# Quantising the second feed-forward's rows inside attention, and mixing on VectorE

### Which function is being tuned?

```python
x = x + 0.5 * ffn(layernorm(x))
x = x + attn(layernorm(x))
x = x + 0.5 * ffn(layernorm(x))

def ffn(x):                       # w_gate, w_up: 352 x 128, w_down: 128 x 352
    h = silu(fp4_linear(x, w_gate)) * fp4_linear(x, w_up)
    return fp4_linear(h, w_down)

def fp4_linear(x, w):             # both sides rounded in blocks of 16
    return einsum('bsk,nk->bsn', fp4_quant_dequant(x), fp4_quant_dequant(w))

def attn(x):
    q, k, v = x @ W_q, x @ W_k, x @ W_v
    scores = where(causal_mask, -inf, einsum('bqd,bkd->bqk', q, k) / sqrt(128))
    return einsum('bqk,bkd->bqd', softmax(scores), v)
```

### What does the change do?

A set of input rows is quantised for sequences 0 to 4 by pieces inside the attention steps 1 to 8, into a buffer `late_xq` of its own for every sequence; for sequences 5, 6 and 7 the same work stands in the steps 0 to 5 of the second feed-forward, each spread over two steps. Before, rows 0 to 3 were quantised between the last attention steps and the first feed-forward steps, and rows 4 to 7 one a step. In attention, ScalarE copies the transposed probabilities of tiles 1 and 2 (VectorE those of 0 and 3), ScalarE normalises the feed-forward's rows, and VectorE scales the mixed rows and adds them to `resid` in one operation a tile, in place of a scaling on ScalarE and an addition on GpSimd. `xn` becomes double. The load of the exponential table by hand is dropped. The hardware loops of attention and of the second feed-forward are written out.

```diff
             attend(0, 0, (1, 2, 3))
-            attend(1, 1, (0,))
-            weights("table for attention")
-            attend(1, 1, (1, 2))
+            attend(1, 1, (0, 1, 2))
             first(B + 1, B + 1, True, (2,))
             attend(1, 1, (3,))
-            loop(eng, attend, 2, B - 3, 2)
-
-            last_rows(0, "statistics")
-            attend(B - 2, B - 2, (0,))
-            last_rows(0, "normalise")
-            attend(B - 2, B - 2, (1,))
-            last_rows(0, "scales")
-            last_rows(1, "statistics")
-            last_rows(0, "rounding")
-            attend(B - 2, B - 2, (2, 3))
-            last_rows(0, "grid")
-            last_rows(1, "normalise")
-            attend(B - 1, B - 1, (0, 1))
-            last_rows(1, "scales")
-            attend(B - 1, B - 1, (2,))
+            steps(attend, 2, B - 3)
+
+            attend(B - 2, B - 2, (0, 1, 2, 3))
+            attend(B - 1, B - 1, (0,))
             last_rows(0, "transpose")
+            attend(B - 1, B - 1, (1, 2))
+            last_rows(1, "transpose")
             attend(B - 1, B - 1, (3,))
-            last_rows(2, "statistics")
-            attend(B, B, (0,))
-            last_rows(1, "rounding")
-            last_rows(2, "normalise")
-            attend(B, B, (1,))
-            last_rows(1, "grid")
             weights("table for feed-forward")
-            last_rows(2, "scales")
-            last_rows(3, "statistics")
-            attend(B, B, (2,))
+            attend(B, B, (0, 1, 2))
             last(0, 0, False, (0,))
-            last_rows(2, "rounding")
+            attend(B, B, (3,))
             last(0, 0, False, (1, 2))
-            last(1, 1, False, (0,))
-            last_rows(3, "normalise")
-            last(1, 1, False, (1,))
-            attend(B, B, (3,))
-            last_rows(2, "grid")
-            last(1, 1, False, (2,))
-            loop(eng, last, 2, B - 3, 2)
-            steps(last, B - 2, B + 1)
+            steps(last, 1, B + 1)
 
...
+        def ahead(m):
+            return 0 <= m < AHEAD
+
+        def rows_to_scale(base, b, k, new_rows):
+            if base == 0:
+                return (b + 1, (k + 1) % 2) if new_rows and seq(k + 1) else None
+            m = AHEAD + (k - 1) // 2
+            return (m, m % 2) if k >= 1 and k % 2 == 1 and m < B else None
+
+        def rows_to_normalise(base, b, k, new_rows):
+            if base == 0:
+                return (b + 2, k % 2) if new_rows and seq(k + 2) else None
+            m = AHEAD + k // 2
+            return (m, m % 2) if k >= 0 and k % 2 == 0 and m < B else None
...
+                        if x1 and not start:
+                            x_add_magic(base + x1[0])
                         if x2:
-                            inv_std(ffn_norm, g + 2, False)
+                            inv_std(ffn_norm, base + x2[0], False)
                         if pair(2 * k - 2):
                             h_rescale(2 * g - 2, 0, start and k == 1)
                     if 2 in parts:
                         if x1:
-                            x_rescale(g + 1, (k + 1) % 2, False)
+                            if start:
+                                pool.wait_ge(s_xT, x1[0] - 1)
+                            x_rescale(base + x1[0], xq[:, x1[1], :, :] if start
+                                      else late_xq[:, bass.ds(x1[0] * T, T), :])
                         if pair(2 * k):
                             h_quotient(2 * g, 0)
                 return step
 
             def att_step(b, k, parts=range(T)):
+                if ahead(k - 2) and 0 in parts:
+                    inv_std(ffn_norm, B + b - 2, False)
+                if ahead(k - 4) and 1 in parts:
+                    x_add_magic(B + b - 4)
                 if seq(k + 2) and 1 in parts:
                     inv_std(att_norm, b + 2, k == -2)
-                if seq(k + 2) and 3 in parts:
+                if seq(k + 2) and 2 in parts:
                     if k >= -1:
                         pool.wait_ge(s_anT, b + 2)
-                    normalise(att_norm, b + 2, b + 2, b + 2)
-                if seq(k - 1) and 3 in parts:
-                    pool.wait_ge(s_mixed, b)
-                    g.tensor_tensor(tiles(b - 1), tiles(b - 1), mixed[:, :, :], ALU.add).then_inc(s_att, 1)
+                    an_normalise(b + 2)
+                if ahead(k - 3) and 3 in parts:
+                    pool.wait_ge(s_xsum, B + b - 3)
+                    x_quotient(B + b - 3, (k - 3) % 2)
+                if ahead(k - 4) and 3 in parts:
+                    x_rescale(B + b - 4, late_xq[:, bass.ds((b - 4) * T, T), :])
 
...
+            def x_normalise(n, b, par, some=range(T)):
+                act.wait_ge(ffn_norm.s_rstd, 2 * n + 2)
+                for t in some:
+                    last = s.activation(xn[:, par, t, :], resid[:, bass.ds(b * T + t, 1), :], ACT.Identity,
+                                        bias=ffn_norm.nmean_rstd[:, t:t + 1], scale=ffn_norm.rstd[:, t:t + 1])
+                if some[-1] == T - 1:
+                    last.then_inc(ffn_norm.s_rows, 1)
 
...
+            def probs_copy(n, i, first):
+                act.wait_ge(s_pT, n + 1)
+                if not first:
+                    act.wait_ge(s_o, n - 1)
+                w = (i + 1) * P
+                s.activation(probsT[:, i % 2, 0:w], b_u[:, i % 2, 0:w], ACT.Copy).then_inc(s_pTc_act, 1)
 
...
-                    if i == 2 and seq(k - 1):
-                        par = (k - 1) % 2
-                        act.wait_ge(s_o, 4 * b)
-                        act.wait_ge(s_rinv, b)
-                        act.wait_ge(s_att, b - 1)
-                        for t in range(T):
-                            last = s.activation(mixed[:, t, :], b_g[:, par, t * P:(t + 1) * P], ACT.Copy,
-                                                scale=rinv[:, par, t:t + 1])
-                        last.then_inc(s_mixed, 1)
+                    if i in (2, 3) and seq(k):
+                        probs_copy(n - 1, i - 1, k == 0 and i == 2)
+                    if i == 0 and ahead(k - 4):
+                        x_scales(B + b - 4)
+                        x_square(B + b - 4)
+                        x_round_number(B + b - 4, 3 + b - 3)
+                    if i == 1 and ahead(k - 2):
+                        act.wait_ge(s_xv, B + b - 3)
+                        x_normalise(B + b - 2, b - 2, k % 2, (0, 1))
+                    if i == 2 and ahead(k - 2):
+                        x_normalise(B + b - 2, b - 2, k % 2, (2, 3))
 
...
-            def probs_copy(n, i, start):
+            def probs_copy(n, i, first):
                 dve.wait_ge(s_pT, n + 1)
-                if not start:
+                if not first:
                     dve.wait_ge(s_o, n - 1)
                 w = (i + 1) * P
-                v.tensor_copy(probsT[:, i % 2, 0:w], b_u[:, i % 2, 0:w]).then_inc(s_pTc, 1)
+                v.tensor_copy(probsT[:, i % 2, 0:w], b_u[:, i % 2, 0:w]).then_inc(s_pTc_dve, 1)
+
+            def add_mixed(b, par):
+
+                dve.wait_ge(s_o, 4 * b + 4)
+                dve.wait_ge(s_rinv, b + 1)
+                for t in range(T):
+                    row = resid[:, bass.ds(b * T + t, 1), :].rearrange("p t d -> p (t d)")
+                    last = v.scalar_tensor_tensor(row, b_g[:, par, t * P:(t + 1) * P], rinv[:, par, t:t + 1], row,
+                                                  ALU.mult, ALU.add)
+                last.then_inc(s_att, 1)
 
             def att_step(b, k, parts=range(T)):
                 for i in parts:
                     n = 4 * b + i
+                    if i == 0 and ahead(k - 2):
+                        dve.wait_ge(ffn_norm.s_stats, B + b - 1)
+                    if i == 3 and ahead(k - 1):
+                        dve.wait_ge(s_att, b)
+                        dve.wait_ge(ffn_norm.s_rstd, 2 * (B + b - 1))
                     if seq(k):
                         dve.wait_ge(s_sc, n + 1)
                         if k > 0:
@@ -966,10 +994,12 @@
                                         negate=True).then_inc(s_nmax, 1)
                     elif i == 1 and seq(k + 2):
                         dve.wait_ge(att_norm.s_stats, b + 3)
+                    if i == 0 and ahead(k - 2):
+                        mean_variance(ffn_norm)
                     if i == 0 and seq(k - 1):
                         probs_copy(n - 1, 3, False)
-                    elif i > 0 and seq(k):
-                        probs_copy(n - 1, i - 1, k == 0 and i <= 2)
+                    elif i == 1 and seq(k):
+                        probs_copy(n - 1, 0, k == 0)
                     if i == 0 and seq(k + 2):
                         dve.wait_ge(s_ffn, b + 3)
                         moments(att_norm, b + 2, b + 2, k == -2)
@@ -979,27 +1009,36 @@
                         par = (k - 1) % 2
                         dve.wait_ge(s_exp, 4 * b)
                         if k >= 3:
-                            dve.wait_ge(s_mixed, b - 2)
```

(98 more changed lines are left out.)

119 lines of the change are left out of this document (54 added, 65 removed).

### What does the profiler show before the change?

One profiled execution on the slowest core, in us unless ns is written; L12 is line 12 of the kernel. 1 busy time (PEld: TensorE's weight loads), 2 busy tenths in 40 slices (PEclk: granted clock), 3 DMA queues, 4 the chain that ended last, 5 costly groups with the idle time before them and its releaser, 6 DMA issues. The chain is left out here.

```text
span 288.1 us, 5651 instructions
## 1 busy us (share of the span) xinstructions
PE 245.2 (85%) x1487; PEld 189.1 (66%) x1487; DVE 221.4 (77%) x549; ACT 181.9 (63%) x417; POOL 212.9 (74%) x283
## 2 busy tenths in 40 slices
PE   0038899999999899999999996976799999999995
PEld 0024557777767769877877784753477678778784
DVE  2986989999999966446655657659999999989670
ACT  2546576777786565756655556385667867775562
POOL 5778598977979786646555597698979779787561
PEclk9999999999999999999999998899999999999999
DMA  6800000000000000000000000000001011011012
GB/s 161 233 0 1 1 1 2 0 1 0 0 0 2 1 0 2 0 2 2 0 3 0 0 0 0 3 0 0 0 3 39 0 36 36 0 39 36 2 45 66
DMA packets 7388, 5.19 MB, mean 18 GB/s; under 512 B 262, under 2 KB 6598, under 8 KB 7366
## 3 DMA queue, kind: packets, MB, share of 16 engines
q1 hardware_dynamic: 7366, 4.93, 6.2%
HBM read 2.83 MB, written 2.10 MB: 17 GB/s over the span
## 5 line engine op out<-in xcount | busy, mean ns | idle before, releaser
L1097 PE MATMUL b_d<-wdT,hqT 128*128 128x128 f32 (+1 forms) x384 | 54.0, 276 | 0.3 <-ACT hqT L644 0.2
L1060 PE MATMUL b_g<-wguT,xqT 128*128 128x352 f32 x128 | 47.6, 495 | 6.5 <-ACT hqT L644 3.7
L492 POOL TENSOR_TENSOR hq<-h_ngrid,h_nscale 128x352 f32<-128x352 f32 x64 | 49.9, 800 | 4.0 <-DVE h_ngrid L893 3.7
L481 POOL TENSOR_TENSOR h_v<-hid,h_inv 128x704 f32<-128x704 f32 x32 | 44.4, 1387 | 10.1 <-DVE h_inv L864 9.4
L1097 PEld LDWEIGHTS b_d<-wdT,hqT 128*128 128x128 f32 (+1 forms) x384 | 47.9, 191 | 1.2 <-ACT hqT L644 1.0
L1068 PE MATMUL b_u<-wguT,xqT 128*128 128x352 f32 x128 | 45.2, 477 | 2.1 <-DVE hid L842 2.1
L1060 PEld LDWEIGHTS b_g<-wguT,xqT 128*128 128x128 f32 x128 | 22.8, 198 | 19.6 <-ACT hqT L644 6.5
L644 ACT ACTIVATE hqT<-b_g 128x384 f32<-128x384 f32 x64 | 28.0, 488 | 11.7 <-PE b_g L1081 11.7
L1068 PEld LDWEIGHTS b_u<-wguT,xqT 128*128 128x128 f32 x128 | 24.1, 198 | 15.4 <-DVE hid L842 3.6
L954 DVE COPY probsT<-b_u 128x128 f32<-128x128 f32 (+3 forms) x32 | 15.6, 488 | 24.0 <-PE b_u L1144 24.0
L842 DVE TENSOR_TENSOR hid<-sg,b_u 128x704 f32<-128x704 f32 x32 | 27.3, 854 | 7.7 <-PE b_u L1068 7.7
(11 more groups left out here) (105 smaller groups left out, 489.8 us busy)
## 6 DMA issues: line engine op xcount, KB each, us to landing
out<-resid SPq DMA_DIRECT2D x8, 256.0 KB, 2.3
resid<-L_attn_x SPq DMA_DIRECT2D x2, 256.0 KB, 4.2
w_gate_raw<-L_ffn_w_gate SPq DMA_DIRECT2D x1, 176.0 KB
w_up_raw<-L_ffn_w_up SPq DMA_DIRECT2D x1, 176.0 KB
w_down_raw<-L_ffn_w_down SPq DMA_DIRECT2D x1, 176.0 KB, 5.5
qkv_raw<-L_attn_W_q SPq DMA_DIRECT2D x1, 64.0 KB, 8.3
qkv_raw<-L_attn_W_k SPq DMA_DIRECT2D x1, 64.0 KB, 3.3
qkv_raw<-L_attn_W_v SPq DMA_DIRECT2D x1, 64.0 KB, 3.7
```

The source lines that it names most:

```text
L481: g.tensor_tensor(h_v4[:, j, :].rearrange("p (n k) -> p n k", k=BLOCK), hid[:, j, :, :].rearrange("p t (n k) -> p (t n) k", k=BLOCK), h_in ...
L492: g.tensor_tensor(hq[:, j, t, 0:F].rearrange("p (n k) -> p n k", k=BLOCK), h_ngrid[:, j, t * F:(t + 1) * F].rearrange("p (n k) -> p n k", ...
L1060: last = t_.matmul(b_g[:, t, 0:F], xqT[:, par, c * P:(c + 1) * P], wguT[:, 0, :], start=True, stop=True)
L1097: last = t_.matmul(at, hqT[0:r, t, c * P:(c + 1) * P], wdT[0:r, c, :], start=False, stop=(c == FC - 1))
```

### How long did it take before?

| | |
|---|---|
| median of 3 executions | 289.08 us (288.81 to 289.11) |
| the profiled execution | 289.92 us, its span 288.1 us, granted clock 0.993 |
| TensorE (PE) busy | 245.2 us, 85% |
| VectorE (DVE) busy | 221.4 us, 77% |
| GpSimd (POOL) busy | 212.9 us, 74% |
| ScalarE (ACT) busy | 181.9 us, 63% |
| PE busy in 40:60, 60:80, 80:100 (first feed-forward) | 18.25, 19.09, 18.84 us of 20 |
| PE busy in 170:180, 180:190, 200:210 | 7.31, 8.31, 8.20 us of 10 |
| PE busy in 280:288.1 | 4.62 us of 8.1 |
| maxima taken by DVE in 134.4:168 (33.6 us) | 17, so four in about 7.9 us |

### What was expected?

The prediction took TensorE to bound the kernel almost everywhere from the middle of attention on, except a gap between attention and the second feed-forward. Its terms summed as 289.1 - 5 - 2 + 3 = 285 us, range 279.5 to 290.5.

### Faster or slower?

The kernel now needs 1.6% less time.

The changed kernel takes 284.66 us (median of 4 runs, 283.94 to 285.16) against 289.10 us: the ratio is 0.9843, with a 95% interval of 0.9817 to 0.9870. The profiled execution took 283.94 us, its span is 282.1 us, against 288.1 us before. The two spans differ by 6.0 us where the medians differ by 4.4. The start accounts for 2.1 us of the 6.0: the first addition of residual rows on TensorE began at 42.21 us in the trace of before and at 40.15 us in that of after. The load of the down weights took 5.5 us from issue to landing before and 4.4 after, and a group of four gate products took 2.71 us before (at 27.87) and 1.45 after (at 26.91), with a granted clock of 1.00 in both. Behind that point the traces differ by 3.9 us, so some 0.5 us of the difference of the medians isn't placed.

The account below looks back on a forecast made before the run.

Parts of the forecast that it names:

- the gap between attention and the second feed-forward: Over 170:210 TensorE idles 9.3 us; with rows 0 to 4 ready, about 5 us go, an estimated 4 us of pipeline filling stays.
- the steady part of the second feed-forward: VectorE loses most of its row work there; TensorE's gaps, about 1 us in 20, shrink, some 2 us in all.
- loaded attention steps: Row work added to attention steps, 3.65 us on VectorE, 3.55 on ScalarE, 5.0 on GpSimd in a full one; 3 us charged.
- The sum of durations: In two or three attention steps VectorE about 8.5 us, ScalarE 8.2, GpSimd 8.6, all over TensorE's 7.9.
- The second reason: In attention, longer queues delay maxima and copies that TensorE waits for; part of the 3 us charged.
- a little load moved: In attention, mixing takes 1.35 us off GpSimd, 1.5 off ScalarE; ScalarE gets two copies of about 0.5, VectorE four 0.26 additions.
- The way it could have ended slower: In-order queues delay maxima, exponentials and copies in five loaded attention steps: 9 us lost against 7 gained; chance of slower 0.21.

### Why was the prediction right, and where its sizes were off?

It forecast 285.0 us from three terms: 5 us off the gap between attention and the second feed-forward, 2 us off the steady part of the second feed-forward, 3 us lost in loaded attention steps. Measured: 284.66 us against 289.10. The direction and the two largest terms were right; that the sum fits to 0.3 us is in part luck, as the steady part gave 1 us less than forecast and two gains that were not forecast gave 1.0 us together. In the traces, behind the start, the difference is made up of 5.0 us from the last attention step and the gap behind it, 1.0 us from the steady part and 1.0 us from the two small gains, less 3.1 us of price in attention: 3.9 us.

**The main cause.** The input rows of the first sequences were made in one chain between the pieces of the last attention steps, and the in-order queues of VectorE and ScalarE passed its waits on to attention: before the change the last attention step took 11.52 us where the others take 7.98, with 2.69 us in which TensorE stood, and the way from there to the first finished rows of the second feed-forward took 38.90 us. Afterwards the two take 8.89 and 36.51 us, together 5.0 us less. That term was right in its size, but not all of it has the reason that was given, that the second feed-forward finds its rows ready. With the new division between the engines alone, and the last addition put ahead of the row work, the two stretches were already 2.2 us shorter (9.97 and 38.27 us), and the kernel took 286.57 us, 2.1 less than before. The early rows bring the other 2.8 us here, and the full change gains about 2.3 us more than that kernel.

TensorE's clock does not explain the difference: before the change it was granted 0.61 from 177.8 to 182.2 us, behind the 2.69 us in which it stood, and afterwards 0.57 from 200 to 204 us, so both kernels have one stretch of about 4 us.

**The price in attention.** The forecast was 3 us, and attention's steps 2 to 6 cost 3.1 us more; a loaded step takes about 8.6 us (one 8.1, one 9.0). With the row work of sequences 1 to 4 left out, the later steps fell back to 7.9 to 8.0 us, attention became 2.9 us shorter, and the kernel took 281.07 us. So the price and its origin were right, but the reasons given for it were not. The sum of durations had VectorE, ScalarE and GpSimd at 8.5, 8.2 and 8.6 us a step, all over TensorE's 7.98. Measured from 133.6 to 177.3 us of the trace, VectorE is busy at most 7.5 us in a step and ScalarE at most 7.25, both under it, and only GpSimd passes it, with 8.1 and 8.2 in two of the five. Neighbouring operations overlap in the records, and the sum counted them one behind the other: the four statistics and four aggregations of a sequence count 1.7 us one by one and take 1.2, half of VectorE's difference. The second reason was that longer queues delay maxima and copies. The maxima were not what was late: ScalarE waited 1.6 us for them from 127 to 177 us, against 4.9 us from 126 to 168 us before the change. Late were the exponentials. All five waits of TensorE in the loaded steps, 1.7 us together, are for probabilities, and each time ScalarE ran the exponential without a pause right behind row work in its own queue, a normalisation or the rounding:

```profile
163.22 0.72 ACT L613 ACTIVATE x_magic<-x_sq,round_base 128x512 f32<-128x512 bf16 x1
163.84 0.46 ACT L727 ACTIVATE probs<-b_s,nmax 128x256 f32<-128x256 f32 x1
164.44 1.13 PE L1180 MATMUL b_s<-anT,aqT 128*128 128x512 f32 x2 [0.26 <-ACT probs L727]
```

The rest of the price stands in TensorE's own busy time, 8.2 to 8.4 us in such a step against 7.98, and stays open, since the ends of its records are modelled.

**The steady part** gave 1.0 us and not 2: 66.45 us from the first to the last finished rows became 65.45. VectorE lost its load, but TensorE had only 0.96 us of gaps in 220:240 and kept 0.61. This is the term that was mis-sized. The two small gains that stand in its place are 0.56 us in the first attention step, which every kernel with ScalarE's copies had and none without them, and 0.45 us at the end of the first feed-forward. There GpSimd normalises attention's rows one tile earlier: before, TensorE waited 1.22 us for them at 101 us, afterwards it does not. This was not tried alone.

**What the prediction did not see** is that the two parts of the change only pay in full together. It counted the new division between the engines as a little load moved. With the early rows but the old division the kernel took 292.4 us, 3.8 us slower than before the change; with the addition on VectorE and the copies left there, 292.4 us; with the copies on ScalarE and the addition left on GpSimd, 294.0 us. There are three ways in which attention's chain of probabilities is held up:

- ScalarE scales the mixed rows. The exponential of a sequence's fourth tile then stands behind four scalings (1.13 us) and two normalisations. This is the largest part of what TensorE waits for: between 142 and 183 us, 4.4 us of 6.2 with the old division and 5.5 of 6.9 with the copies alone on ScalarE. In the changed kernel, where this scaling is VectorE's, these waits come to 1.0 us. No run moved the scaling and the addition one without the other, so their shares are read from the waits and not from a time.
- GpSimd adds. VectorE's statistics of the same rows wait for it in VectorE's queue (7.8 us in four waits with the old division, 13.7 us with the copies moved), and the next maxima behind them. Of TensorE's waits 1.8 and 1.4 us come from this.
- VectorE adds and copies everything. The two waits above are gone, but its own queue is so long (7.9 us busy in steps of 9.1, then 9.1 in steps of 10.5) that the fourth maximum comes late: ScalarE waits up to 2.06 us for it, and TensorE 6.0 us in all.

Of the divisions that were run with the early rows only the full one keeps a step at 8.6 us. The full division with the rows in their old places, and the last addition in the third piece of its step as in the changed kernel, was slower as well, 290.92 us: the last addition queued behind row work, and TensorE stood 6.1 us for it.

**The way it could have ended slower** was named in the prediction as 1.8 us lost in each of five loaded steps, 291 us. The three kernels without the full division are near this case: their attention took 68.2 to 69.1 us from its first to its last copy of the values, against 61.8 before and 61.7 in the changed kernel, so 6.4 to 7.3 us were lost.

The written-out loops are no source of the gain as far as this was tried: by themselves they made the kernel before 0.4% slower (289.65 against 288.61 us), which the prediction did not count.

### What carries over to other kernels?

When work is moved ahead into a stage that one engine bounds, it costs time before the other engines are full: here a step of 8.0 us grew to 8.6 with VectorE 7.5 us busy and ScalarE 7.25. Look at each queue in order: a piece that waits for another engine delays everything behind it, and so does a long piece ahead of an operation that the bounding engine waits for. So put pieces a step after their inputs, keep the queue short in front of the exponentials and maxima, and let the engine that reads a result next also produce it. A move that loses alone can be what makes another pay: the early rows alone lost 3.8 us, the new division alone lost 2.3 (and won 2.1 with one addition placed earlier), and together they won 4.4.

### What did the runs show of the hardware?

A subtraction on VectorE with both inputs in SBUF, 128x512, took 674 ns at its fastest and up to 1742 ns where GpSimd was at work beside it. In the kernel with all copies and the addition on VectorE three of them averaged 1138 ns; one of 1.37 us started 0.2 us after a GpSimd operation of 1.04 us. The like operation with one input in a PSUM bank took 679 to 682 ns in all nine traces, mostly with GpSimd at work beside it. The Trainium skill, "SBUF — State Buffer", section "Who interferes with whom", says that a VectorE instruction with two SBUF inputs contends with a GpSimd instruction that reads SBUF, and that one with at most one SBUF input, outside the 2-port performance modes, does not; these durations agree.

In the changed kernel TensorE was busy 1.80 of 4 us in 196:200 with a granted clock of 1.00, and in 200:204 the clock was 0.57, so part of it at the lower level of 1.2 GHz; a group of four up products there took 2.71 us where others take 1.45. In the run without the rows 1 to 4 no such group stands in the transition, and its transition was 35.59 us against 36.51. Before the change TensorE was busy 0.10 of 2.70 us in 175:177.7, and then the clock was 0.61 until 182.2.

The first residual addition on TensorE began at 40.15 to 42.21 us in the nine traces. Single traces are better compared behind such a point. That the start moves by itself is not shown: it was 40.15 to 40.75 us in the changed kernel and the four built from it, and 40.93 to 42.21 us in the kernel before and the three built from it.
